# Two of the three products that start a head pair's key and query factors move from VectorE to GpSimd

## The edit

GpSimd forms k times alpha into `ka` (in its last level, ahead of `add_m`) and q times alpha into `kq` (at the end of its step). VectorE then makes one product, `pa` times `ka`, into `kq`. The waits follow: `turn_k` and `prep_k` wait for that product, since it reads `pa`, and `level(b, 0)` and `grow_kq(b, 0)` wait for both writers of `kq`.

```diff
             def level(b, l):
                 if l == 0:
                     pe.wait_ge(kq_start.sem, kq_start.at(0, b))
+                    pe.wait_ge(q_start.sem, q_start.at(0, b))
...
             def turn_k(b):
                 if b + 1 < HP:
-                    pe.wait_ge(kab_done.sem, kab_done.at(0, b + 1))
+                    pe.wait_ge(kq_start.sem, kq_start.at(0, b + 1))
...
-            def scale_alpha(b):
-                dve.wait_ge(bb_mm.sem, bb_mm.at(0, b))
-                dve.wait_ge(alpha_done.sem, alpha_done.at(0, b))
-                nc.vector.tensor_tensor(ka[:, :], pa[:, :], al[:, :], ALU.mult).then_inc(kab_done.sem, 1)
             def start_kq(b):
                 w = kq[b % 3]
-                dve.wait_ge(q_read.sem, q_read.at(0, b))
-                nc.vector.tensor_tensor(view(w, 2 * C + Q, [[2 * C, NCF], [1, C]]), view(qs, LEAD, [[C, NCF], [1, C]]),
-                                        view(al, LEAD, [[C, NCF], [1, C]]), ALU.mult).then_inc(kq_start.sem, 1)
-                dve.wait_ge(kab_done.sem, kab_done.at(0, b))
-                dve.wait_ge(k_read.sem, k_read.at(0, b))
+                dve.wait_ge(bb_mm.sem, bb_mm.at(0, b))
+                dve.wait_ge(ka_done.sem, ka_done.at(0, b))
                 halved = [[C, NC], [Q, 2], [1, Q]]
-                nc.vector.tensor_tensor(view(w, 0, [[2 * C, NC], [3 * Q, 2], [1, Q]]), view(ka, 0, halved), view(kr2[b % 2], 0, halved),
+                nc.vector.tensor_tensor(view(w, 0, [[2 * C, NC], [3 * Q, 2], [1, Q]]), view(pa, 0, halved), view(ka, 0, halved),
                                         ALU.mult).then_inc(kq_start.sem, 1)
...
+            def scale_by_alpha(b):
+                pool.wait_ge(alpha_done.sem, alpha_done.at(0, b))
+                pool.wait_ge(k_read.sem, k_read.at(0, b))
+                pool.wait_ge(kq_start.sem, kq_start.at(0, b - 1))
+                nc.gpsimd.tensor_tensor(ka[:, :], kr2[b % 2][:, :], al[:, :], ALU.mult).then_inc(ka_done.sem, 1)
+
+            def start_q(b):
+                pool.wait_ge(alpha_done.sem, alpha_done.at(0, b))
+                pool.wait_ge(q_read.sem, q_read.at(0, b))
+                pool.wait_ge(o_mm.sem, o_mm.at(0, max(b - 2, 0)))
+                nc.gpsimd.tensor_tensor(view(kq[b % 3], 2 * C + Q, [[2 * C, NCF], [1, C]]), view(qs, LEAD, [[C, NCF], [1, C]]),
+                                        view(al, LEAD, [[C, NCF], [1, C]]), ALU.mult).then_inc(q_start.sem, 1)
...
             def step(b):          # GpSimd
                 for l in range(LEVELS):
                     grow_kr(b, l)
                     if l == 0 and b > 1:
                         square_y(b - 1)
+                    if l == LEVELS - 1 and b + 1 < HP:
+                        scale_by_alpha(b + 1)
                     add_m(b, l)
...
                 if b > 1:
                     norm_y(b - 1)
+                if b + 1 < HP:
+                    start_q(b + 1)
             multiply_qk(0)
+            scale_by_alpha(0)
+            start_q(0)
             start_m(0)
             step(0)
```

More of the change, by code:

```diff
@@ L109 @@
                 yT_copy=1),
-    vector=dict(tT_start=1, tT_up=LEVELS - 2, norm_steps=4, bv_done=1, kab_done=1, kq_start=2, lvl_done=LEVELS,
+    vector=dict(tT_start=1, tT_up=LEVELS - 2, norm_steps=4, bv_done=1, kq_start=1, lvl_done=LEVELS,
                 kq_up=LEVELS, t_start=1, t_up=LEVELS - 1, x_done=NS - 1, o_done=1, s_done=NS - 1, y_sum=1,
                 y_recip=1, acc_done=1),
-    gpsimd=dict(qk_done=1, diag_done=1, kr_up=LEVELS, tot_up=LEVELS, mt_up=LEVELS, y_sq=1, y_norm=1))
+    gpsimd=dict(qk_done=1, ka_done=1, q_start=1, diag_done=1, kr_up=LEVELS, tot_up=LEVELS, mt_up=LEVELS, y_sq=1, y_norm=1))
 CHAIN_SIGNALS = ("x_mm", "u_mm", "o_mm", "su_mm", "yT_mm", "out_mm", "u_copy", "rms_sqrt", "yT_copy", "x_done", "o_done",
@@ L330, in stage_b @@
         (q_read, k_read, alpha_done, norm_sqrt, u_copy, y_copy, kh_copy, rms_sqrt, yT_copy) = signals["scalar"].values()
-        (tT_start, tT_up, norm_steps, bv_done, kab_done, kq_start, lvl_done, kq_up, t_start, t_up, x_done, o_done,
+        (tT_start, tT_up, norm_steps, bv_done, kq_start, lvl_done, kq_up, t_start, t_up, x_done, o_done,
          s_done, y_sum, y_recip, acc_done) = signals["vector"].values()
-        (qk_done, diag_done, kr_up, tot_up, mt_up, y_sq, y_norm) = signals["gpsimd"].values()
+        (qk_done, ka_done, q_start, diag_done, kr_up, tot_up, mt_up, y_sq, y_norm) = signals["gpsimd"].values()
         def tile(c):
@@ L508, in prep_k @@
                 if b == 1:
-                    pe.wait_ge(kab_done.sem, kab_done.at(0, 0))
+                    pe.wait_ge(kq_start.sem, kq_start.at(0, 0))
                 elif b:
@@ L738, in read_q @@
                 nc.scalar.activation(sqb[:, 0, LEAD:], q_bank(b)[:, LEAD:], ACT.Square).then_inc(q_read.sem, 1)
-                act.wait_ge(kq_start.sem, kq_start.at(0, b - 1))
+                act.wait_ge(q_start.sem, q_start.at(0, b - 1))
                 act.wait_ge(qk_done.sem, qk_done.at(0, b - 1))
@@ L885, in grow_kq @@
                     dve.wait_ge(kq_start.sem, kq_start.at(0, b))
+                    dve.wait_ge(q_start.sem, q_start.at(0, b))
                 else:
@@ L1037, in step @@
                     take_s(b, 6)
-                if more:
-                    scale_alpha(b + 1)
                 if b:
@@ L1056, in _ @@
             dve.wait_ge(beta_done, 1)
-            for prepare in (norms, scale_v, scale_alpha, start_kq):
+            for prepare in (norms, scale_v, start_kq):
                 prepare(0)
@@ L1131, in grow_kr @@
                     pool.wait_ge(alpha_done.sem, alpha_done.at(0, b))
-                    pool.wait_ge(kq_start.sem, kq_start.at(0, b))
+                    pool.wait_ge(ka_done.sem, ka_done.at(0, b))
                 else:
```

## The program it belongs to

```python
def step(s, inp):
    qt, kt, vt, at, bt = inp
    s = s * at[..., None]
    u = jnp.einsum('bhd,bhdv->bhv', kt, s)
    s = s + bt[..., None, None] * (kt[..., None] * (vt - u)[..., None, :])
    out = jnp.einsum('bhdv,bhd->bhv', s, qt)
    return (s, out)
# 16 heads of 64; alpha = sigmoid(h @ alpha_w + alpha_b) per channel, beta per head and token
```

## Where the time went without the edit

| | before |
|---|---|
| median of the timed runs | 461.67 us (460.91 to 462.44) |
| the profiled execution: time, span of its slowest core | 463.25 us, 461.5 us |
| spans of the 8 cores | 452.9 to 461.5 us |
| busy in the span: PE, DVE, ACT, POOL | 398.5, 310.5, 185.2, 161.4 us |

### Its profile

One profiled execution on the slowest core, in us unless ns is written; L12 is line 12 of the kernel. 1 busy time (PEld: TensorE's weight loads), 2 busy tenths in 40 slices (PEclk: granted clock), 3 DMA queues, 4 the chain that ended last, 5 costly groups with the idle time before them and its releaser, 6 DMA issues. The chain is left out here.

```text
span 461.5 us, 15126 instructions; the slowest of 8 cores (452.9 to 461.5 us)
## 1 busy us (share of the span) xinstructions
PE 398.5 (86%) x6463; PEld 299.0 (65%) x6463; DVE 310.5 (67%) x588; ACT 185.2 (40%) x410; POOL 161.4 (35%) x215
## 2 busy tenths in 40 slices
PE   2769988899899898998978999999979978969976
PEld 2346868588676786876868766475346766347764
DVE  4247786977869778688777513255896747985743
ACT  4424344343352433434322311141355844365842
POOL 1328584962844747537455200000420000320010
PEclk9978999999999999999999975899995999996997
DMA  7873000000000000000000000000000000000000
GB/s 171 240 238 96 4 3 4 2 4 3 3 6 3 4 3 4 4 3 3 4 3 4 4 1 1 0 1 0 0 0 1 1 2 0 0 1 0 1 0 17
DMA packets 8085, 9.68 MB, mean 21 GB/s; under 512 B 1066, under 2 KB 6612, under 8 KB 8020
## 3 DMA queue, kind: packets, MB, share of 16 engines
q1 hardware_dynamic: 8020, 8.73, 6.9%
HBM read 8.53 MB, written 0.20 MB: 19 GB/s over the span
## 5 line engine op out<-in xcount | busy, mean ns | idle before, releaser
L467 PE MATMUL b_wk<-b_td,b_em 64*64 64x64 f32 x1280 | 47.5, 223 | 2.3 <-DVE b_em L875 2.0
L721 ACT ACTIVATE b_ysb<-b_wk 128x512 f32<-128x512 f32 x40 | 23.9, 597 | 59.0 <-PE b_wk L467 59.0
L1849 POOL TENSOR_TENSOR d_qx<-d_qx,d_qc 128x1024 f32<-128x1024 f32 x6 | 14.1, 2348 | 91.8 <-DVE d_qx L1724 91.8
L467 PEld LDWEIGHTS b_wk<-b_td,b_em 64*64 64x64 f32 x1280 | 42.8, 138 | 5.2 <-DVE b_em L875 4.4
L717 ACT ACTIVATE b_us<-b_xo 64x128 f32<-64x128 f32 x64 | 17.4, 272 | 69.7 <-PE b_xo L410 69.4
L1123 POOL TENSOR_TENSOR b_mt<-b_mt,b_em 128x192 f32<-128x192 f32 x48 | 39.0, 813 | 17.7 <-DVE b_em L875 17.6
L452 PE MATMUL b_lv<-b_kq,b_kr 64*64 64x64 f32 x1536 | 37.5, 228 | 5.7 <-DVE b_kq L890 3.7
L484 PE MATMUL b_wk<-b_ysb,b_tT 64*64 64x64 f32 x1024 | 38.3, 221 | 0.4 <-ACT b_ysb L721 0.2
L875 DVE TENSOR_TENSOR b_em<-b_lv,w_masks 128x512 f32<-128x512 f32 x48 | 32.7, 681 | 7.3 <-PE b_lv L452 6.8
L452 PEld LDWEIGHTS b_lv<-b_kq,b_kr 64*64 64x64 f32 x1536 | 30.8, 138 | 10.4 <-DVE b_kq L890 7.0
L1137 POOL TENSOR_TENSOR b_kr<-b_kr,b_tot 128x256 f32<-128x256 f32 x40 | 26.9, 674 | 28.3 <-PE b_lv L452 28.2
(11 more groups left out here) (241 smaller groups left out, 942.7 us busy)
## 6 DMA issues: line engine op xcount, KB each, us to landing
w_wqkv<-in_wqkv_dram SPq DMA_DIRECT2D x2, 768.0 KB
w_ff<-in_ff_w_dram SPq DMA_DIRECT2D x3, 256.0 KB, 4.9
w_w<-in_w_dram SPq DMA_DIRECT2D x2, 341.0 KB
w_wv<-in_v_w_dram SPq DMA_DIRECT2D x1, 512.0 KB, 5.9
w_wo<-in_out_w_dram SPq DMA_DIRECT2D x1, 512.0 KB, 11.4
w_awo<-in_wo_dram SPq DMA_DIRECT2D x2, 256.0 KB
w_wqka<-in_k_w_dram SPq DMA_DIRECT2D x1, 448.0 KB, 7.2
w_wqka<-in_q_w_dram SPq DMA_DIRECT2D x1, 448.0 KB, 8.2
```

Source lines behind the costliest of these rows:

```text
L467: mm = nc.tensor.matmul(wk[r, h, cols(c)], em[r, e_slot(l, h), cols(c)], td[b % 2][r, h, cols(c)], start=True, stop=True)
L721: nc.scalar.activation(ysb[:, :, :], wk[:, :, 0:TC], ACT.Copy).then_inc(y_copy.sem, 1)
```

## Measured

Run time went up by 1.5%.

| | before | after |
|---|---|---|
| median of the timed runs | 462.72 us (10 runs) | 469.61 us (11 runs) |
| ratio after / before | | 1.0153, 95% interval 1.0119 to 1.0187 |
| the profiled execution: time, span of its slowest core | 463.25, 461.5 us | 472.22, 470.4 us |

The account below looks back on a forecast made before the run. TensorE was taken to set each paired step's end, VectorE some waits in the middle. 461.7 + 4.2 (six steps) - 1.0 (prologue) = 464.9, forecast as 465.0 us, range 460.3 to 470.0.

Parts of the forecast that it names:

- The work taken off VectorE at the end of a step gives nothing back: Steady step's end: products of 0.55 and 0.69 us are affected, but ahead of VectorE's 0.28 us wait for TensorE; no gain.
- The new k product meets the norm steps and holds the `b_bk` product up by 0.7 us: VectorE's norm steps: GpSimd's k times alpha, from 196.03 to about 197.14, delays the product due at 196.45 by 0.7 us.
- So the step grows by 0.7 us, six times, 4.2 us: Six steps with both state chain and next pair: TensorE already waits, so each grows 0.7 us, 4.2 us in all.
- The prologue saves 1.0 us: Ahead of the steps: VectorE loses products of 0.69 and 0.55 us, a norm collision takes back some 0.2; about 1.0 saved.
- GpSimd's q product comes in time: End of GpSimd's step: the q product starts after its y normalisation and should be ready in time; no cost given.
- The forecast's mechanism: VectorE against GpSimd: a VectorE operation with all operands in SBUF seems to wait until GpSimd's has ended; prologue example 0.83 us.
- The rival: Waits on `turn_k` and on level 0 for both writers of `kq`: these, not collision and shut-out, cost the time; no chance given.

## Review

### Why the prediction was right in its direction and short in its size

The forecast was 465.0 us from 461.7, so 3.3 us slower, in a range of 460.3 to 470.0. Measured: 469.61 against 462.72 us, ratio 1.0153 (1.0119 to 1.0187), about 7 us slower: about twice the forecast change, and inside the range only near its upper end.

**The main cause.** The two products moved to GpSimd meet VectorE operations that have all operands in SBUF, and these wait until GpSimd is through. It costs 0.53 us in each of steps 1 to 6, 3.2 us in all, where GpSimd's product of k and alpha stands in the way of the small operations by which VectorE scales beta with the norms of the keys (into `b_bk`). And it costs 3.1 us more at the turn from step 1 to step 2 (63.03 - 58.90 = 4.13 us, less twice 0.53), where GpSimd's run of 18 products that scale the attention layers' rotary tables, now with the q product at its head, shuts VectorE's first `b_kq` product of step 2 out: it takes 4.10 us instead of 1.41, TensorE stands still for 3.52 us instead of 0.82, and behind that its granted clock is 0.79 instead of 1.00 over 8 us. With the k product moved to a place where GpSimd idles, the steady step went from 30.16 to 29.50 us; with the tables spread over the steps, the 4.10 us became 0.84; with both, steps 0 to 6 took 200.66 us, against 209.43 with the change and 202.00 in the kernel before. The whole kernel then took 0.9888 of the time before (0.9752 to 1.0025), too loose to say more.

**Point by point.**

- *The work taken off VectorE at the end of a step gives nothing back.* Nearly right. VectorE waits there for TensorE, 0.28 us before and 0.77 after. What came back is 0.13 us a step: with the collision removed the step takes 29.50 us, against 29.63 before.
- *The new k product meets the norm steps and holds the `b_bk` product up by 0.7 us, and TensorE waits as much longer for the state.* Right in mechanism and size: the product went from 0.17 to 0.83 us, TensorE's wait from 0.35 to 1.02. GpSimd's product took 1.27 us, not the 1.11 estimated.
- *So the step grows by 0.7 us, six times, 4.2 us.* Somewhat too much: 0.53 us each, 3.2 us, since 0.13 us came back at the end of the step.
- *The prologue saves 1.0 us.* Right: from the first norm operation to the end of the product into `b_kq` it took 5.00 us before (core 5, 27.11 to 32.11) and 4.07 after (core 4, 26.38 to 30.45), 0.93 less. The median core started its first subtraction into `b_tT` 0.70 us earlier.
- *GpSimd's q product comes in time.* It does in the steady steps. **This is the step that failed, by what it left out:** the sum took every step for a steady one and had no term for the turn from step 1 to step 2, where GpSimd is busy without a gap for over 10 us and the q product lengthens its run. That term, put at nothing, is 3.1 us. With the q product alone on GpSimd, steps 1 and 2 took 60.36 us against 58.90; with the k product alone 59.65, which is less than twice the collision (1.06) above it; both halves together gave 63.03. Neither half alone had the shut-out: the product took 0.71 us with the q half and 0.95 us with the k half.
- Steps 0 to 6 together grew by 7.4 us. The named costs are 3.2 and 3.1; step 0 grew by 0.75 us, where the `b_bk` product took 1.06 us, and the rest is TensorE's clock, cut in single steps on some cores.

The forecast's mechanism is what the Trainium skill, "SBUF — State Buffer", section "SBUF: two separate sides", states: VectorE and GpSimd have one port pair in common, and it is an exclusive lock; of a VectorE operation with two SBUF inputs and a GpSimd operation that reads SBUF, the one that starts first holds it for the whole instruction, and "the other fully blocks". For a single meeting the trace agrees (0.83 us, ending within 0.02 us of GpSimd's product). At the head of step 2 the waiting engine did not get in at the end of the operation that held it: it was held past the last table product and four more operations of GpSimd, to 90.66. Why it lost those turns after and not before is open. What goes with it is the moment. In the changed kernel VectorE's product started 0.27 to 0.30 us ahead of GpSimd's product into `b_kr`, on all eight cores; with the k product moved away it was the same 0.28 to 0.30 us, and again it was held for 4.07 to 4.09 us. In the kernel before it was 0.02 to 0.03 us ahead and took 1.41 us; with the k product alone on GpSimd 0.44 us behind, and with the tables spread 0.56 us behind, 0.95 and 0.84 us. With the q product alone on GpSimd it started 1.65 us ahead, during the table products, and was not held (0.71 us). So it is set by the program, but no run here varied that moment by itself.

The rival, that the new semaphore waits cost the time, falls: with all of them in place and only the k product moved the steady step was 29.50 us, and with all of them in place and only the tables spread the 4.10 us were gone.

### What to carry to other kernels

Before an all-SBUF operation goes from VectorE to GpSimd, look up in the timeline what VectorE does during the whole of its new span, and give it a place where VectorE is idle or works from PSUM: the same k product cost 0.53 us a step in one place of GpSimd's order and nothing in another. Go through the steps that are not like the others, too, where an engine carries one-off work; a gapless run of small operations was the worst neighbour here, and spreading it cost nothing: it won the kernel before 0.56 us in its steps. A VectorE operation that is busy for several times its usual time (0.83 us instead of 0.17, 4.10 instead of 1.41) was here a wait that the profile booked as work.

### What the runs showed of the hardware that was not expected

VectorE's wait for GpSimd has no upper bound of one operation: 4.08 to 4.10 us, past the end of several GpSimd operations.

An idle time of TensorE cost more than itself: behind the 3.52 us the granted clock was 0.79 over 8 us, a mean of stretches at 1.2 and at 2.4 GHz, and step 2 ran 0.35 us over the steady one even after the odd start (30.51 against 30.16). With the k product moved it ran 1.37 us over it (30.87 against 29.50).

The last chain, behind the eight steps, was long or short with the clock. In one and the same execution of the kernel before it was granted 0.54 and 0.50 on core 5, near the lower level of 1.2 GHz, and 0.92 and 0.91 on core 7:

```profile
270.00:280.00 10.00, 10.00 (x64) 6.69 (x63) 1.13 (x4) 1.31 (x4) 0.00 (x0) 0.54 0.00 0
280.00:290.00 10.00, 9.23 (x49) 6.00 (x49) 4.27 (x11) 1.37 (x4) 0.00 (x0) 0.50 0.01 2
```

```profile
270.00:280.00 10.00, 9.21 (x85) 6.41 (x86) 3.72 (x10) 1.10 (x5) 0.00 (x0) 0.92 0.01 2
280.00:290.00 10.00, 9.85 (x25) 4.29 (x23) 2.42 (x5) 1.30 (x3) 0.00 (x0) 0.91 0.00 0
```

That stretch of the program took core 5 59.2 us and core 7 52.5 us. The metric is the slowest core, so a difference of some tenths of a per cent between two kernels can be this alone: with the k product alone on GpSimd steps 0 to 6 were 3.7 us longer than before, and the ratio was 1.0011. What sets on which cores the cut falls was not tried.
